# Softmax denominators and masked-key weights carried through DRAM, attention loop written out, bf16 copies of q and k on ScalarE

**Profile.** The page is one execution under the profiler, slowest core; times in us unless marked ns, Lnnn a source line. Parts: engine busy times, 40 slices in busy tenths (PEclk is TensorE's granted clock), DMA queues, the critical chain, the costliest instruction groups (busy, mean ns, idle before and its releaser), DMA issues. The chain is left out here.

```text
span 2925.1 us, 38808 instructions
## 1 busy us (share of the span) xinstructions
PE 2514.2 (86%) x10364; PEld 1247.1 (43%) x10364; DVE 1892.0 (65%) x4369; ACT 792.6 (27%) x1060; POOL 1268.0 (43%) x1124
## 2 busy tenths in 40 slices
PE   4589898989999898989898989898989893787787
PEld 3234444444434343434343444444444442665664
DVE  3666776768686867676767676776767683435435
ACT  1113232323333232323232323333323330101101
POOL 0016464646464555546463736464646360011010
PEclk8669999999999999999999999999999996988998
DMA  4331323222223232323223231313222225120120
GB/s 130 110 88 53 91 60 75 67 69 67 70 65 87 61 84 63 85 51 84 70 66 76 59 87 49 94 50 86 67 69 67 69 67 169 72 86 14 72 86 14
DMA packets 176692, 215.46 MB, mean 74 GB/s; under 512 B 76817, under 2 KB 94417, under 8 KB 176593
## 3 DMA queue, kind: packets, MB, share of 16 engines
q1 hardware_dynamic: 176592, 214.57, 28.0%
HBM read 80.48 MB, written 26.74 MB: 37 GB/s over the span
## 5 line engine op out<-in xcount | busy, mean ns | idle before, releaser
L534 POOL TENSOR_TENSOR acc<-acc,probs 128x512 f32<-128x512 f32 (+1 forms) x960 | 1084.4, 1162 | 566.8 <-ACT probs L754 564.8
L624 PE MATMUL ps_s<-qq,kk 128*128 128x512 f32 (+3 forms) x1284 | 654.6, 510 | 56.5 <-ACT probs L754 38.2
L754 ACT ACTIVATE probs<-ps_s 128x1024 f32<-128x1024 f32 (+2 forms) x640 | 552.6, 897 | 420.5 <-PE ps_s L626 272.0
L802 DVE TENSOR_REDUCE partial<-ps_bg 128x1 f32<-128x512 f32 x816 | 548.0, 685 | 136.7 <-PE ps_bg L565 129.8
L565 PE MATMUL ps_bg<-k_bf,q_pad 128*128 128x512 bf16 (+3 forms) x1360 | 521.2, 384 | 130.0 <-DVE partial L802 80.4
L645 PE MATMUL ps_o<-probs,v 128*64 128x512 f32 (+3 forms) x2560 | 608.4, 567 | 0.0
L626 PE MATMUL ps_s<-qm,kl 128*128 128x512 f32 (+3 forms) x1284 | 481.6, 375 | 0.0
L552 PE MATMUL ps_bg<-xs,w_in 128*128 128x512 f32 x816 | 390.1, 603 | 22.5 <-DMA xs<-xn_turned 17.8
L565 PEld LDWEIGHTS ps_bg<-k_bf,q_pad 128*128 128x128 bf16 x1360 | 136.2, 100 | 615.9 <-DVE partial L802 324.8
L527 POOL TENSOR_TENSOR acc<-probs 128x512 f32<-128x512 f32 x96 | 120.7, 1278 | 544.0 <-ACT probs L754 544.0
L624 PEld LDWEIGHTS ps_s<-qq,kk 128*128 128x128 f32 x1284 | 258.1, 201 | 224.4 <-ACT probs L754 112.9
(11 more groups left out here) (108 smaller groups left out, 2112.7 us busy)
## 6 DMA issues: line engine op xcount, KB each, us to landing
xs<-xn_turned SPq DMA_DIRECT2D x70, 512.0 KB, 3.7
kk<-hi_k SPq DMA_DIRECT2D x272, 128.0 KB, 2.4
c_o_in<-heads_turned SPq DMA_DIRECT2D x10, 2048.0 KB, 7.9
qq<-hi_q SPq DMA_DIRECT2D x136, 128.0 KB, 2.4
qq<-lo_q SPq DMA_DIRECT2D x136, 128.0 KB, 2.4
qm<-hi_q SPq DMA_DIRECT2D x136, 128.0 KB, 2.4
kl<-lo_k SPq DMA_DIRECT2D x136, 128.0 KB, 2.4
heads_turned<-o_out SPq DMA_DIRECT2D x64, 256.0 KB, 2.0
```

Source lines behind the costliest of these rows:

```text
L534: g.tensor_tensor(acc[h][:, group % 2, q0:q0 + w], acc[h][:, group % 2, q0:q0 + w], probs[h][:, t % NP_SLOTS, at:at + w], ALU.add).then_in ...
L624: pe.matmul(out, kk[h][:, kb * P:(kb + 1) * P], qq[h][:, q], start=True, stop=False, skip_group_check=True)
L754: nc.scalar.activation(probs[h][:, t % NP_SLOTS, 0:width], ps_s[:, h, 0:width], ACT.Exp, scale=SCORE_SCALE).then_inc(p_ready, 1)
L802: e.reduce_max(to, ps_bg[:, n % 2, 0:w], AX.X).then_inc(max_read, 1)
```

**Timings so far.**

- time, median of 3 runs: 2928.91 us (2927.09 to 2936.23)
- the profiled execution: time, span: 2926.89 us, 2925.1 us
- busy over the span: PE, PEld, DVE: 2514.2 (86%), 1247.1 (43%), 1892.0 us (65%)
- busy: ACT, POOL: 792.6 us (27%), 1268.0 us (43%)
- instructions: 38808
- DMA queue of SP: 176592 packets, 214.57 MB, 28.0% of the 16 engines
- instruction queues: 100 packets, 0.89 MB
- maxima, full width, on DVE (L802): 816 of 685 ns, 548.0 us
- copy of a 128x512 tile out of PSUM by ACT (L716): 583 ns
- DVE and ACT busy, 1450 to 1600 us: 108.62 us, 47.77 us
- heads' output stored by DMA: 64 of 256 KB, 2.0 us to landing

**Reference program.**

```python
def attention(residual, W_key, W_query, W_values, W_output, ...):     # B=2, S=2048, D=256, 16 heads of 64
    keys    = einsum('bse,neh->bsnh', residual, W_key) + Bias_key      # queries, values alike
    scores  = einsum('bknh,bqnh->bnqk', keys, queries) / sqrt(64)
    scores  = where(q_idx < k_idx, 1e-10, scores)     # a masked key keeps a score of about 0, not -inf
    probs   = softmax(scores, axis=3)
    return einsum('bqnh,nhe->bqe', einsum('bnqk,bknh->bqnh', probs, values), W_output) + Bias_output

x = x + attention(layernorm(x), ...)
x = x + ffn(layernorm(x))        # three blocks of two 256x256 linear layers with LoRA, layernorm, gelu
```

**Change tried.** The spreading of the maxima over partitions by PE (`bc`) goes, with the 128x512 weights, denominators and reciprocals that DVE worked on. Instead ACT turns the 8x128 maxima into weights, SP stores them to DRAM and reads them back, once as 32x16 numbers for each group and head (the denominators' share, multiplied on POOL) and once spread over 64 partitions for each head. ACT copies the sums of probabilities out of PSUM; SP brings them into 32 partitions of 16 for each head, DVE adds and inverts 32x32 numbers, and SP carries the inverses to DRAM and back, spread over the partitions. The bf16 copies of q and k are made on ACT, not on DVE. The loops over the 16 pairs are written out on every engine, and what belongs to a pair past the last is left out. The order of SP's queue is written anew.

```diff
-FIN = [("vt", 0, 3), ("bc", 3, 30), ("vt", 3, 50), ("den", 3, 60), ("bc", 2, 68), ("mt", 3, 72), ...
-       ("bc", 0, 118), ("mt", 0, 119), ("den", 0, SLOTS)]
+FIN = [("vt", 0, 3), ("vt", 3, 50), ("den", 3, 60), ("mt", 3, 72), ("vt", 2, 86), ("mt", 2, 96), ("den", 2, 98),
+       ("den", 1, 110), ("vt", 1, 112), ("mt", 1, 114), ("mt", 0, 119), ("den", 0, SLOTS)]
+MASKED_SLOT = {3: 30, 2: 68, 1: 101, 0: 118}
+INVERT_SLOT = {3: 67, 2: 105, 1: 117, 0: SLOTS + 7}
+NORMAL_SLOT = {3: 75, 2: 113, 1: SLOTS + 5, 0: SLOTS + 15}
...
 # SP
+                def load_masked(i):
+                    sp.wait_ge(e_kept, START + 64 * (i + 1))
+                    sp.wait_ge(masked_den_ready, START + i)
+                    sp.dma_start(e_sq[...], kept[i % 2]...).then_inc(e_sq_in, 16)
+                def spread_masked(i, c):
+                    if nth(i, c) >= 2:
+                        sp.wait_ge(masked_num_ready, START + nth(i, c) - 1)
+                    for h in range(2):
+                        sp.dma_start(e0[64 * h:64 * h + 64, c % 2, :], kept[i % 2, c, 4 * h:4 * h + 4]...to_broadcast(
+                                         [64, CH])).then_inc(e0_in[c % 2], 16)
+                def take_den(i, c):
+                    sp.wait_ge(fin_read, START + fin_before(i, fin_index("den", c)) + 1)
+                    sp.wait_ge(inverse_ready, START + nth(i, c))
+                    for h in range(2):
+                        sp.dma_start(den_sq[:, h, :], den_rows[64 * h:64 * h + 1, :]...).then_inc(den_sq_in, 16)
+                def put_inverse(i, c):
+                    sp.wait_ge(inverse_ready, START + nth(i, c) + 1)
+                    sp.dma_start(inverses[c % 2]..., inverse[:, :, :]).then_inc(inverse_kept, 16)
+                def spread_inverse(i, c):
+                    sp.wait_ge(inverse_kept, START + 16 * (nth(i, c) + 1))
+                    if nth(i, c) >= 2:
+                        sp.wait_ge(o_ready, START + nth(i, c) - 1)
+                    for h in range(2):
+                        sp.dma_start(scale[64 * h:64 * h + 64, c % 2, :],
+                                     inverses[c % 2, h:h + 1].to_broadcast([64, CH])).then_inc(scale_in[c % 2], 16)
...
-                with sp.Fori(0, N) as i:
+                for i in range(N):
+                    more = i + 1 < N
+                    if i:
+                        spread_inverse(i - 1, 1); install_chunk(i, 0); take_den(i - 1, 0)
+                        store_heads(i - 1, 1); put_inverse(i - 1, 0)
+                    ...
 # PE (ACT, DVE and POOL alike: range(N), and nothing for a pair past the last)
-                with pe.Fori(0, N) as i:
+                for i in range(N):
...
-                        if PROJ_SLOT[u] == n:
+                        if PROJ_SLOT[u] == n and i + 1 < N:
                             project(i + 1, u)
-                    if MAX_SLOT <= n < MAX_SLOT + NMAX:
+                    if MAX_SLOT <= n < MAX_SLOT + NMAX and i + 1 < N:
                         max_unit(i + 1, n - MAX_SLOT)
-                        if kind == "bc":
-                            spread_max(c, before)
 # ACT
+                    if m == 0:
+                        for h in range(2):
+                            nc.scalar.copy(q_pad[h][own, cols(c)], hi[0][own, cols(c)].bitcast(F32))
+                    else:
+                        nc.scalar.copy(k_bf[:, cols(c)], hi[1][:, cols(c)].bitcast(F32)).then_inc(bf_ready, 1)
...
+                    else:      # kind "den"
+                        act.wait_ge(den_sq_in, START + 32 * nth(j, c))
+                        nc.scalar.copy(den_rows[:, :], ps_fin[:, :]).then_inc(fin_read, 1)
-                    nc.scalar.activation(e0[:, :], ps_fin[:, :], ACT.Exp, bias=masked_bias[:, 0:1], scale=SCORE_SCALE)
+                    nc.scalar.activation(e8[:, c, :], m_row[:, c, :].bitcast(F32), ACT.Relu, scale=-SCORE_SCALE)
+                    nc.scalar.activation(e8[:, c, :], e8[:, c, :], ACT.Exp, bias=masked_bias[32:40, 0:1], scale=-1.0)
 # POOL, ahead of tile 6 of each pair
+                            g.tensor_tensor(masked_den[:, i % 2], e_sq[:, :, :, :], keys_after[:, :, :, :], ALU.mult)
 # DVE
-                        for h in range(2):
-                            e.tensor_copy(q_pad[h][own, cols(c)], hi[0][own, cols(c)].bitcast(F32))
-                        e.tensor_copy(k_bf[:, cols(c)], hi[1][:, cols(c)].bitcast(F32)).then_inc(bf_ready, 1)
...
-                    e.tensor_scalar(e0[:, :], e0[:, :], 1.0, None, ALU.min)
                     e.scalar_tensor_tensor(masked_num[:, :], v_sum[:, cols(group)], v_tail[:, group:group + 1],
-                                           e0[:, :], ALU.subtract, ALU.mult)
-                    e.scalar_tensor_tensor(masked_den[:, :], keys_after[:, :], float(CH * (3 - group)),
-                                           e0[:, :], ALU.add, ALU.mult)
+                                           e0[:, group % 2, :], ALU.subtract, ALU.mult)
...
-                    e.tensor_tensor(den[:, :], ps_fin[:, :], masked_den[:, :], ALU.add)
-                    e.reciprocal(part, part)         # four quarters of 128x128
-                    e.tensor_tensor(o_out[:, group % 2, :], num[:, :], den[:, :], ALU.mult)
+                    e.tensor_tensor(total[:, :, :], den_sq[:, :, :], masked_den[:, i % 2, group], ALU.add)
+                    e.reciprocal(inverse[:, :, :], total[:, :, :])        # 32x32 numbers
+                    e.tensor_tensor(o_out[:, group % 2, :], num[:, group % 2, :], scale[:, group % 2, :], ALU.mult)
```

More of the change, by code:

```diff
@@ L348, in attention @@
         neg_max = sb("neg_max", [P, 4, 8])
-        m_row = sb("m_row", [8, 4, P], F32R)
+        rows = sb("rows", [40, 4, P], F32R)
+        m_row, e8 = rows[0:8], rows[32:40].bitcast(F32)
         junk = sb("junk", [P, 2, CH], BF16)
@@ L361, in attention @@
         acc = [sb(f"acc{h}", [P, 2, CH]) for h in range(2)]
-        e0 = sb("e0", [P, CH])
+        e_sq = sb("e_sq", [32, 4, 2, 16])
+        masked_den = sb("masked_den", [32, 2, 4, 2, 16])
+        e0 = sb("e0", [P, 2, CH])
         masked_num = sb("masked_num", [P, CH])
-        masked_den = sb("masked_den", [P, CH])
-        num = sb("num", [P, CH])
-        den = sb("den", [P, CH])
+        num = sb("num", [P, 2, CH])
+        den_rows = sb("den_rows", [P, CH])
+        den_sq = sb("den_sq", [32, 2, 16])
+        total = sb("total", [32, 2, 16])
+        inverse = sb("inverse", [32, 2, 16])
+        scale = sb("scale", [P, 2, CH])
         o_out = sb("o_out", [P, 2, CH])
@@ L397, in attention @@
         tail_ready = sem("tail_ready")
-        e0_ready = sem("e0_ready")
-        step = sem("step")
+        after_ready = sem("after_ready")
+        above_ready = sem("above_ready")
+        e_ready = sem("e_ready")
+        e_kept = sem("e_kept")
+        e_sq_in = sem("e_sq_in")
+        e0_in = [sem(f"e0_in{b}") for b in range(2)]
+        masked_den_ready = sem("masked_den_ready")
+        masked_num_ready = sem("masked_num_ready")
+        den_sq_in = sem("den_sq_in")
+        total_ready = sem("total_ready")
+        inverse_ready = sem("inverse_ready")
+        inverse_kept = sem("inverse_kept")
+        scale_in = [sem(f"scale_in{b}") for b in range(2)]
         num_ready = sem("num_ready")
@@ L408, in fin_before, with nth @@
         def fin_before(i, k):
-            return NFIN * i + NFIRST + k
+            return NFIN * i + NFIRST + sum(pair_of(i, kind, c) < N for kind, c, at in FIN[:k])
         def fin_index(kind, c):
             return [e[:2] for e in FIN].index((kind, c))
+        def nth(i, group):
+            return 4 * i + 3 - group
         start_counts(nc, sems)
@@ L458, in _, with store_heads @@
+                def store_heads(i, c):
+                    sp.wait_ge(o_ready, START + nth(i, c) + 1)
+                    sp.dma_start(ot[i // n_pairs, i % n_pairs, 3 - c], o_out[:, c % 2]).then_inc(o_stored[c % 2], 16)
                 load_weights(0)
@@ new lines, in _ @@
+                for i in range(N):
+                    more = i + 1 < N
+                    if i:
+                        spread_inverse(i - 1, 1)
+                        install_chunk(i, 0)
+                        take_den(i - 1, 0)
+                        store_heads(i - 1, 1)
+                        put_inverse(i - 1, 0)
+                    if more:
+                        load_x(i + 1, 1)
+                    load_masked(i)
+                    spread_masked(i, 3)
+                    if i:
+                        spread_inverse(i - 1, 0)
+                    spread_masked(i, 2)
+                    if i:
+                        store_heads(i - 1, 0)
+                    if more:
+                        load_x(i + 1, 0)
+                    if i + 2 < N:
+                        load_weights(i + 2)
+                        load_x(i + 2, 3)
+                        load_x(i + 2, 2)
+                    spread_masked(i, 1)
+                    if more:
```

(90 more changed lines are left out.)

124 lines of the change are left out of this document (61 added, 63 removed).

**Outcome.** Faster: a run takes 4.0% less time than it did.

The kernel after takes 2813.95 us (median of 4 runs, 2809.5 to 2817.14) against 2932.57 us for the kernel before on the same chip: a ratio of 0.960, 95% interval 0.957 to 0.962, or 119 us less. The forecast was 2705 us in a range of 2620 to 2820, so the result lies in the range, 6 us from its upper end.

What follows compares the result with a forecast made beforehand. The prediction took PE, held up by DVE, as the bound. Near 12 us a pair gave 180 us over 15 pairs, plus 45 us from the dropped seventeenth pair: 225 us off 2929, about 2705 us, range 2620 to 2820.

Steps and rivals of the forecast that it cites:

- DVE holds PE in the slots where it takes the maxima, and lighter DVE work frees it: Maximum matmuls: most PE idle time, 130 us in all, ends with DVE taking a maximum; DVE loses near 27 us a pair.
- A stall costs twice, through the clock: PE after a 3.81 us idle: the same matmul took 0.61 us against a mean of 0.384.
- Of the idle and slow-clock time, 20 us a pair, I expect some 9 to go: PE in each pair: lighter DVE work removes some 9 of 20 us; some waits end with ACT or a DMA.
- 12 us a pair with the spreading matmuls: PE in each pair: some 9 us of idle and slow-clock time plus about 2.7 us of spreading matmuls go.
- ACT takes on about 9 us a pair and was 32% busy, so it should not bound: ACT in each pair: about 9 us of added work, expected not to bound the kernel.
- The last pair saves 50 us, the chain at the end gives 5 back: Seventeenth pair's projections (about 20 us), maximum matmuls (about 15) and stalls go, 50 us; the longer DRAM chain returns 5.
- The strongest way to the other side: DMA round trips land late, DVE blocks, PE stalls 6 us in each of four groups a pair; about 3065 us.
- The sum: Whole kernel: 180 us over 15 pairs plus 45 us from the dropped seventeenth pair, 225 us; 2929 becomes about 2705.
- a preparation that the forecast held to be hardly touched: First pair's preparation: holds part of PE's idle time before the maximum matmuls, which the change hardly touches.

**Why the prediction had the direction right and the size wrong.**

The measured 119 us have two main causes, told here by the time from one pair of heads to the next. In 14 ordinary pairs this fell from 140.0 to 135.3 us, 65 us in all: DVE, without the reciprocals and the full-width denominators, takes PE's maxima out in time, and PE no longer spreads the maxima over the partitions. The reciprocals' part is shown: put back on DVE, on data that nothing reads, they cost 41 us. And the written-out loop drops the preparation of a pair that nobody uses, 40 us in the last pair. Two losses that the change brought held back another 95 us in the ordinary pairs, as the time of a pair went on to 128.5 us with both made smaller: transfers of new keys that stood in SP's queue behind transfers waiting for DVE, and bf16 copies on ACT directly ahead of the exponentials. The result is within the forecast's range, near its upper end.

- **DVE holds PE in the slots where it takes the maxima, and lighter DVE work frees it: right.** PE's waits for DVE fell from 7.4 to 1.9 us a pair. With the sixteen reciprocals a pair back on DVE the kernel took 2855.3 us, and the waits for DVE doubled, from 39.9 to 83.6 us over the span. What the denominators and the spreading matmuls are worth alone was not tried.
- **A stall costs twice, through the clock: right in kind, too large in size.** The granted clock went from 0.95 to 0.97 over a pair, and behind an idle stretch of 5.75 us it was 0.51 for 6 us, which costs about 3 us more, not another 5.75. Where an edit took 3.2 us of wait out of a pair, the pair became 4.4 us shorter.
- **"Of the idle and slow-clock time, 20 us a pair, I expect some 9 to go", 12 us a pair with the spreading matmuls: wrong, it was 4.7.** The waits for DVE went as foretold, but two new ones came, and PE's idle time in a pair was 13.7 us after against 11.8 us before. PE's wait for the keys' transfers grew from 1.0 to 5.8 us a pair, since in SP's one queue twelve such transfers now stood behind two that carry the inverses to DRAM and back and that waited for DVE and for each other. With the twelve put ahead the kernel took 2752.2 us, 62 us less. PE's wait for the exponentials grew from 2.5 to 4.8 us a pair, through the bf16 copies on ACT.
- **"ACT takes on about 9 us a pair and was 32% busy, so it should not bound": right in the work, wrong in the conclusion.** ACT took on 10.2 us a pair and was even then busy for only 41% of it (55.01 of 134.56 us), and yet the copies cost 53 us, since they stood directly ahead of the exponentials: with the copies back on DVE the kernel took 2761.1 us. DVE had time for them, as they fall into the slots of the projections, where it takes no maxima. This half of the change was a loss.
- **The last pair saves 50 us, the chain at the end gives 5 back: nearly right.** The last pair saved 40 us, and nothing was given back (the rest of the span became 3 us shorter). The kernel before with only the spare pair left out was 48 us faster, 43 us of it in that pair. What was missing is a stall of PE of 17.2 us in the last pair, where DVE's addition of 32x32 numbers stood behind POOL's unbroken additions. With a pause of 1.1 us put into them, the keys ahead in the queue and the copies on DVE, the last pair took 87.7 us instead of 99.8 without the pause, and the kernel 2700.5 us.
- **The strongest way to the other side, round trips through DRAM that come late, 24 us a pair in four stalls: it came in another form, and about a fifth as large.** PE was held little by DVE waiting for them; SP's queue was held, and with it the transfers behind: 4.8 us a pair of PE's time.

With both losses made smaller the forecast's size was there: with the keys put ahead and the copies on DVE a pair took 11.5 us less than before, against the 12 forecast, and the kernel 2712.6 us, against 2705. The sum put the new transfers at nothing and named late round trips only as a way to the other side; it took the new ACT work as free because ACT had room on average. That the totals agree within 8 us is in part luck, as the parts differ: the forecast counted 15 pairs, 180 us, and there are 14 such pairs, 161 us, with another 17 us ahead of the first pair's end, in a preparation that the forecast held to be hardly touched. Of these 17 us 2 us are scatter of the start, behind code that no edit touches: the first projection matmul came between 102.1 and 114.1 us in the eight kernels profiled. The other 15 us lie in the first pair's preparation, and which part of the change gave them was not tried.

**What to carry to other kernels.**

When a step is moved to DMA, read the issuing queue in its order: a transfer that waits for a result stops every transfer behind it, and the ones to look for are those whose target comes free just then. When work is moved to an engine with a low busy share, look at what stands behind it in that engine's program: the 192 copies on ACT were 118.6 us of its work, and 53 us of that became time of the kernel, because they stood directly ahead of the bottleneck's next input. Where a loop prepares its next turn, its last turn can be much too long (140 us against 97 to 100 here).

**What the runs showed of the hardware.**

POOL can hold DVE up for much longer than one instruction. In the kernel after, an addition of 32x32 numbers lasted 25.25 us; in the five other kernels with the loop over 16 pairs written out and no pause on POOL one DVE instruction each with its operands in SBUF (the same addition, a product of 128x512, a minimum with a scalar) took 19.0 to 25.2 us. Each stood beside an unbroken run of POOL additions and ended within 0.6 us of a gap in it. Elsewhere the same addition takes 0.18 us, the median of its 64. With a single pause of 1.1 us put into POOL's run the addition took 1.48 us, from its start to the beginning of the pause. The Trainium skill, page "SBUF — State Buffer", section "Who interferes with whom", says that a DVE instruction with two inputs in SBUF and a GpSimd instruction that reads SBUF exclude each other through a shared port pair, held for a whole instruction. The traces agree on who blocks whom; but with instructions of about 1.1 us on POOL the wait was some 20 of them long, so it did not end with the first POOL instruction that ended. There the measurement decides. That the port is the cause is the page's account; the runs show the wait and what ended it. The minimum, which has one operand in SBUF and a scalar, was held too, 22.69 us, and no run shows through what.

In a row of transfers each took 0.6 to 0.66 us to issue on SP, small or large (8 of 512 bytes in 4.97 us, twelve of 128 KB in 8 us). So the twelve for one chunk were not in place before PE needed them even with the queue's order altered: 2.6 us a pair were left. The Trainium skill, page "Trainium Kernel Development and Optimization", section "Key Constraints", says that transfers issued from several engines run on the same 16 DMA engines, so that this saves only the time of issue; no run here shows that.

The matmuls of the first stage ran at different speeds in different executions of the same code, and not by the granted clock: from 30 to 40 us that clock is 1.00 in the kernel before, where the matmul of the LoRA factors with 256 columns took 374 ns in the median, and 1.00 in the one without the spare pair, where it took 629 ns. What decides between the two no run shows.
